# A convolution, attention and experts kernel: GpSimd splits the last expert's weights and rounds the masks, the first norm runs in two column parts, and v takes three taps outside TensorE

## The chip, the cores and the metric

The kernel runs on the 8 cores of one Trainium2 chip, one image for each core, the same weights for all. Each core has TensorE (PE, matmuls; its weight loads are listed as PEld), VectorE (DVE), ScalarE (ACT), GpSimd (POOL) and SyncE (SP, which issues most DMAs). Matmuls write to PSUM (banks `bank[0]` to `bank[7]`), all else lies in SBUF. The metric is device time in microseconds of the slowest core. Cores don't exchange data.

## The reference, cut

```
x = x + conv_attention(group_norm(x))           # (8, 128, 16, 16)
t = tokens(x)                                   # 256 tokens x 128 channels per image
t = t + window_attention(layernorm(t))
t = t + experts(layernorm(t))

conv_attention: fm = channel_layernorm(x) * g
    q, k, v = dwconv3x3(conv1x1(fm, w))         # each with its own weights
    q = softmax(q over a head's 16 channels) * scale;  k = softmax(k over pixels)
    out = conv1x1(silu(q @ (k.T @ v)), w_out)
window_attention: 16 window tokens attend to chunks of 15 tokens; each of the
    240 others to 17 neighbours and to its window token; out @ W_out + b_out
experts: weights = softmax(xf @ gate_W + gate_b); the two largest of 8 are kept (comb)
    for each of 8 experts: h = gelu(xf @ W1 + b1); y = h @ W2 + b2; out += comb * y
```

## The kernel before

Each core holds its image as one tile of 128 channels by 256 pixels (`PIX`), so nearly every step is one instruction per engine. The code is written engine by engine (`block.tensor`, `scalar`, `gpsimd`, `vector`, `sync`); each engine runs its instructions in the written order and waits on semaphores that the others raise. No scheduler moves anything: an instruction that waits holds up all that is written behind it on its engine.

**First norm** (L408 to L447 on TensorE). Fifteen products of zeros (`keep_clock`, L423) run while the data arrive. Group statistics come through L428 to L432, with one product of zeros and then four more behind them. ScalarE makes `grstd` and from it `scaled_center` (L743); L437 multiplies it with `xs` into bank 4. L439 and L440 transpose the q and k weights into bank 3, ScalarE scales them into `first_w` (L748). ScalarE squares bank 4 (L745), VectorE copies it to `xc` (L946), L443 takes the mean of the squares, ScalarE makes `rstd` (Ln, then Exp, L725 and L727), and L446 and L447 project q and k. All are 256 columns wide.

**Convolutions.** TensorE does q's nine taps and most of v's as products with diagonal matrices (`depthwise`, L454), two halves of 128 pixels each; GpSimd makes the diagonals (L877). VectorE does k's taps. Of v's nine taps the four in `VALUE_TAPS` are done outside TensorE: the first by ScalarE, three by VectorE (`value_tap`, L990), the last of which writes `v_part`; L473 adds them into v transposed. The convolution's output goes through silu into banks 3 and 7 (L503, L504).

**Second norm and attention.** ScalarE squares bank 3 (`sq2`, L782), VectorE copies it to `xc2` (L1014), then mean (L509), projections (L511, L512), `rstd2`. Score banks are first filled with masks, by products of the identity with the constants `bandmask` and `wmask` in fp32 (L500, L514, L518, L558). The value bias enters the same way, by L517 (`ones` with `bv`). L522 makes the window tokens' scores from `qwin`, L530 the local ones from ScalarE's `qpar`. ScalarE copies the values to `avn` (L810).

**Experts.** Every weight and activation of the experts is split into a rounded part (hi) and its remainder (lo) in the type fp32r, and a product is three single passes: hi with hi, lo with hi, hi with lo (`PASSES`). ScalarE rounds the weights (`high_weights`, L734), GpSimd subtracts for the lo part (`low_weights`, L886), for each of 8 experts and two layers. The last expert's two come late: ScalarE rounds them between the gelus of experts 1 and 2, GpSimd subtracts after the gate. The hidden activations: ScalarE's gelu (L844), for the two upper tiles also a rounded copy (L846); VectorE rounds the two lower ones (`high_tiles`, L1113) and subtracts (`low_tiles`, L1122). TensorE computes `hidden(e)` (L619), then `output(e - 1)` (L643), in turn; a tile has 128 of the 512 hidden units. The last expert's output (`last_output`, L656) takes all hi parts first (L667), then the lo ones (L670).

**The gate.** VectorE, ScalarE and GpSimd work out `comb` in small steps (L1137 to L1170, L898 to L911). TensorE transposes it (L703, ahead of the last output tile of expert 1), VectorE copies it (L1173), and SP writes it to HBM and reads it back broadcast over the partitions as `share`, in four loads of two experts each (L397, L400). `weigh(e)` (L1129) multiplies an output with its share; for experts 0 to 5 it is queued on VectorE between the low tiles of experts 4 to 6:

```
WEIGHED_AFTER = {(4, 0): (0,), (4, 1): (1,), (5, 0): (2,), (5, 1): (3,), (6, 0): (4,), (6, 1): (5,)}
```

The output of expert 4 and later waits for `weigh(e - 4)`, whose bank it takes. GpSimd adds the first six weighed outputs (L921), VectorE the last two (L1190), and SP stores the result.

## Time and profile before

| | |
|---|---|
| median of 3 runs | 73.45 us (73.40 to 73.57) |
| the profiled execution | 73.17 us, its slowest core's span 71.5 us |
| spans of cores 0 to 7 | 70.4, 70.2, 71.3, 71.2, 70.6, 70.9, 71.5, 71.3 us |
| busy on core 6 | PE 63.8, PEld 56.3, DVE 45.3, ACT 47.4, POOL 38.2 us |

The spans are from the first to the last instruction of a core; the time of the execution includes what lies around them. A busy TensorE is not one at its peak, since a matmul's record includes its way through the array; an fp32 product has two records, an fp32r one has one. A timeline row gives the start, the time from its first to its last moment, the engine, line and operands, and in brackets how long the engine had been idle and who ended that.

### The profile page before, as it was taken

What the parts mean: (1) busy time and instruction counts of PE and PEld (TensorE: products, weight loads), DVE (VectorE), ACT (ScalarE), POOL (GpSimd) and SP (SyncE); (2) the same over time, 40 slices, a digit from 0 to 9 for tenths busy, and PEclk for the clock granted to TensorE, in tenths of its full rate; (3) what the DMA queues carried; (4) which work ended last, traced back from release to release, by engine and by line L of the source; (5) the groups of instructions that cost most, each with busy time, mean ns of one, the idle gap of its engine ahead of it and who ended that gap; (6) DMA issues with size and microseconds to landing.
All of it is one profiled execution on the core that took longest, in us unless ns stands there. A gap on an engine that the chain in (4) does not pass through costs nothing.

```text
span 71.5 us, 1750 instructions; the slowest of 8 cores (70.2 to 71.5 us)
## 1 busy us (share of the span) xinstructions
PE 63.8 (89%) x631; PEld 56.3 (79%) x631; DVE 45.3 (63%) x122; ACT 47.4 (66%) x112; POOL 38.2 (53%) x55
## 2 busy tenths in 40 slices
PE   5999999999969999999999959999878999999900
PEld 5997576999958677787977559997868999999800
DVE  2042116788964255758863087977799598999960
ACT  3404359759669896869358879799591968769100
POOL 3908999995999715002912910077970055649000
PEclk9999999999999999999999999999999999999999
DMA  0947899999950000000000000000016860000002
GB/s 0 227 133 237 302 310 298 306 316 348 330 200 14 0 0 0 5 14 0 0 9 0 0 0 0 0 9 0 0 14 83 247 232 26 5 0 0 0 0 73
DMA packets 2780, 6.67 MB, mean 93 GB/s; under 512 B 450, under 2 KB 979, under 8 KB 2772
## 3 DMA queue, kind: packets, MB, share of 16 engines
q1 hardware_dynamic: 2480, 6.42, 29.4%
q10 hardware_dynamic: 292, 0.15, 0.8%
q8 instruction: 5, 0.08, 0.4%
q14 instruction: 3, 0.02, 0.1%
HBM read 6.43 MB, written 0.14 MB: 92 GB/s over the span
## 4 chain that ended last, share of the span: by engine, by line
PE 66%; DVE 18%; issue 5%; POOL 4%; ACT 3%; DVEq 0%
PE bank L619 9%; PE bank L643 7%; DVE hid_split_lo L1122 7%; PE bank L454 7%; PE bank L423 7%; DVE prod_y L1129 2%; PE bank L589 2%; PE bank L437 2%; PE bank L443 2%; PE bank L530 2%; PE bank L414 1%; DVE hid_split_hi L1113 1%; PE bank L564 1%; PE bank L446 1%; PE bank L447 1%
## 5 line engine op out<-in xcount | busy, mean ns | idle before, releaser
L886 POOL TENSOR_TENSOR w_split_lo<-expert,w_split_hi 128x512 fp32r<-128x512 f32 x16 | 20.5, 1305 | 11.6 <-ACT w_split_hi L734 11.6
L844 ACT ACTIVATE hid<-bank,expert 128x256 f32<-128x256 f32 x32 | 13.5, 477 | 4.7 <-PE bank L619 4.6
L1122 DVE TENSOR_TENSOR hid_split_lo<-hid,hid_split_hi 128x512 fp32r<-128x512 f32 (+1 forms) x19 | 13.8, 749 | 0.2
L619 PE MATMUL bank<-hs_split_hi,w_split_hi 128*128 128x256 f32 x32 | 9.1, 288 | 0.8 <-DVE hs_split_hi L1097 0.8
L921 POOL TENSOR_TENSOR X<-X,prod_y 128x256 f32<-128x256 f32 x6 | 5.7, 951 | 7.2 <-DVE prod_y L1129 6.8
L734 ACT ACTIVATE w_split_hi<-expert 128x512 fp32r<-128x512 f32 x16 | 9.5, 625 | 0.0
L619 PE MATMUL bank<-hs_split_hi,w_split_lo 128*128 128x256 f32 x32 | 8.9, 282 | 0.0
L643 PE MATMUL bank<-hid_split_hi,w_split_hi 128*128 128x256 f32 x28 | 8.2, 291 | 0.7 <-DVE hid_split_lo L1122 0.7
L619 PE MATMUL bank<-hs_split_lo,w_split_hi 128*128 128x256 f32 x32 | 8.8, 285 | 0.0
L643 PE MATMUL bank<-hid_split_lo,w_split_hi 128*128 128x256 f32 x28 | 8.1, 290 | 0.0
L643 PE MATMUL bank<-hid_split_hi,w_split_lo 128*128 128x256 f32 x28 | 7.9, 282 | 0.0
L619 PEld LDWEIGHTS bank<-hs_split_hi,w_split_hi 128*128 128x128 f32 x32 | 6.1, 190 | 1.1 <-POOL w_split_lo L886 1.1
L846 ACT ACTIVATE hid_split_hi<-bank,expert 128x256 fp32r<-128x256 f32 x14 | 6.8, 487 | 0.0
L619 PEld LDWEIGHTS bank<-hs_split_hi,w_split_lo 128*128 128x128 f32 x32 | 6.1, 191 | 0.0
L643 PEld LDWEIGHTS bank<-hid_split_hi,w_split_hi 128*128 128x128 f32 x28 | 5.3, 190 | 1.0 <-POOL w_split_lo L886 0.9
L423 PE MATMUL bank<-const-float32-0.0 128*128 128x256 f32 x20 | 5.3, 442 | 0.8 <-PEq L1219 0.8
L619 PEld LDWEIGHTS bank<-hs_split_lo,w_split_hi 128*128 128x128 f32 x32 | 6.0, 191 | 0.0
L454 PEld LDWEIGHTS bank<-diag,q_side 128*128 128x128 f32 x36 | 5.3, 230 | 0.7 <-POOL diag L877 0.6
L643 PEld LDWEIGHTS bank<-hid_split_lo,w_split_hi 128*128 128x128 f32 x28 | 5.3, 190 | 0.2
L454 PE MATMUL bank<-diag,q_side 128*128 128x128 f32 x36 | 5.4, 316 | 0.0
L643 PEld LDWEIGHTS bank<-hid_split_hi,w_split_lo 128*128 128x128 f32 x28 | 5.3, 191 | 0.0
L1113 DVE CAST hid_split_hi<-hid 128x512 fp32r<-128x512 f32 (+1 forms) x11 | 4.4, 398 | 1.4 <-ACT hid L844 1.4
(252 smaller groups left out, 138.8 us busy)
## 6 DMA issues: line engine op xcount, KB each, us to landing
expert<-in_expert SPq DMA_DIRECT2D x8, 514.5 KB, 11.2
share<-comb_rows SPq DMA_DIRECT2D x4, 256.0 KB, 5.6
con<-in_const SPq DMA_DIRECT2D x1, 342.0 KB, 9.7
attn_w<-in_attn SPq DMA_DIRECT2D x1, 324.0 KB, 8.6
conv_w<-in_conv SPq DMA_DIRECT2D x1, 199.0 KB, 3.7
taps_w<-in_taps ACTq DMA_DIRECT2D x1, 137.0 KB, 2.8
X<-in_x SPq DMA_DIRECT2D x1, 128.0 KB, 2.6
out<-X SPq DMA_DIRECT2D x1, 128.0 KB, 1.8
```

Source lines behind the costliest of these rows:

```text
L423: mm(P[i], zero.broadcast_to([C, C]), zero.broadcast_to([C, PIX]), start=True, stop=True)
L437: mm(P[4], scaled_center[:, :], xs[:, :], start=True, stop=True).then_inc(centered, 1)
L454: t = mm(tile(out, half), neighbours(sides[x], x, y, half), tile(diag[m], 3 * n + y), start=(n == 0 and half == 0 and y == 0), stop=(m == ...
L619: return mm(P[f], tile(w_split[e][0][a], f), hs_split[b][:, :], start=(a, b) == PASSES[0], stop=(a, b) == PASSES[-1])
L643: t = mm(P[FT + e % Y_BANKS], tile(w_split[e][1][a], f), hid_split[e % 2][b][:, f * PIX:(f + 1) * PIX], start=(f == 0 and (a, b) == PASSES ...
L734: S(w_split[e][layer][0][:, :], raw_weight(e, layer), ACT.Copy).then_inc(w_hi, 1)
L844: S(hid[e % 2][:, pixel], P[f], ACT.Gelu, bias=b1(e, f)).then_inc(gelu_done, 1)
L846: S(hid_split[e % 2][0][:, pixel], P[f], ACT.Gelu, bias=b1(e, f)).then_inc(gelu_hi, 1)
L886: G.tensor_tensor(w_split[e][layer][1][:, :], raw_weight(e, layer), w_split[e][layer][0][:, :].bitcast(F32), ALU.subtract).then_inc(w_read ...
L921: G.tensor_tensor(X2[:, :], X2[:, :], prod_y[e % Y_BANKS][:, :], ALU.add).then_inc(added, 1)
L1113: V.tensor_copy(hid_split[e % 2][0][:, part], hid[e % 2][:, part]).then_inc(hid_hi, 1)
L1122: V.tensor_tensor(low, hid[e % 2][:, part], high.bitcast(F32), ALU.subtract).then_inc(hid_lo, 1)
```

## The change

- **Last expert.** ScalarE no longer rounds its weights. GpSimd does, and subtracts, after `aqs_ready` in the attention: all of W1, and the first half of W2. The other half is used unsplit: in `last_output`, hidden tiles 2 and 3 are one fp32 product each, so ScalarE's rounded copies and VectorE's last two low tiles of this expert go.
- **Masks.** GpSimd rounds the identity and the masks to fp32r once; the four mask products become single-pass ones. The bias of v leaves TensorE: a new DMA on ScalarE's queue brings it broadcast, and VectorE adds it while it makes `avn`, in ScalarE's place.
- **First norm.** The centring product, the square, the copy, the mean and the rsqrt run on columns 0 to 143 and 144 to 255 separately. `scaled_center` and the q and k part of `first_w` go from ScalarE to VectorE; the two transposes go ahead of the centring product, and two of the four products of zeros there go.
- **v.** `VALUE_TAPS` loses tap 6; TensorE does it (two more products).
- **Second norm.** The square is VectorE's, from bank 3 and `xc2`; the order on TensorE is k projection, mean, q projection, biases.
- **Gate.** The transpose of `comb` stands behind all of expert 1's output and the first hidden tile of expert 3.

```diff
+UPPER = (HALF + 1) * HW
-            return {0: singles, NE - 1: [(0, FT // 2)] + singles[FT // 2:]}.get(e, [(0, FT // 2), (FT // 2, FT)])
+            return {0: singles, NE - 1: [(0, FT // 2)]}.get(e, [(0, FT // 2), (FT // 2, FT)])
-        VALUE_TAPS = (2, 5, 8, 6)
+        VALUE_TAPS = (2, 5, 8)
@@ tensor
+            def place_mask(dst, name, first):
+                at = CONST_AT[name][0] - CONST_AT["bandmask"][0] + first
+                return mm(dst, ident_rounded[:, :], masks[:, at:at + PIX], start=True, stop=True, skip_group_check=True)
...
-            mm(P[0], mean, sq[:, :], start=True, stop=True).then_inc(var_ready, 1)
+            mm(P[0][:, 0:UPPER], mean, sq[:, 0:UPPER], start=True, stop=True).then_inc(var_ready, 1)
+            pe.wait_ge(sq_rest, 1)
+            mm(P[1][:, UPPER:], mean, sq[:, UPPER:], start=True, stop=True).then_inc(var_rest, 1)
...
-                    for y in range(3 if (m, n) != (1, 1) else 2):
+                    for y in range(3):
...
-            for k in range(TILES):
-                mm(bank[7][:, k * C:(k + 1) * C], ones[0:1, :], bv[:, :], start=(k == 0), stop=False, skip_group_check=True)
-            mm(P[2], ident, const("wmask"), start=True, stop=False)
+            place_mask(P[2], "wmask", 0)
...
-                for f in range(FT):
+                for f in range(FT // 2, FT):
+                    pe.wait_ge(gelu_done, e * FT + f + 1)
+                    mm(acc, tile(raw_weight(e, 1), f), hid[e % 2][:, f * PIX:(f + 1) * PIX], start=False, stop=False)
+                for f in range(FT // 2):
...
@@ scalar
-            act.wait_ge(center_made, 1)
-            S(scaled_center[:, :], center, ACT.Copy, scale=grstd[:, :]).then_inc(scaled_ready, 1)
-            S(sq2[:, :], P[3], ACT.Square).then_inc(sq_ready, 1)
-            S(avn[:, :], P[7], ACT.Copy).then_inc(avn_ready, 1)
-                    if e > 0 and f >= FT // 2:
+                    if 0 < e < NE - 1 and f >= FT // 2:
-                    if e in (1, 2) and f == FT - 1:
-                        high_weights(13 + e, 14 + e)
@@ gpsimd
+            G.tensor_copy(ident_rounded[:, :], ident).then_inc(masks_ready, 1)
+            G.tensor_copy(masks[:, :], con[:, first_mask:first_mask + 2 * PIX + NW]).then_inc(masks_ready, 1)
             low_weights(2, 10)
             pool.wait_ge(aqs_ready, 1)
+            pool.wait_ge(expert_in[NE - 1], 16)
+            for layer, columns in ((0, FF), (1, FF // 2)):
+                high, low = (t[:, 0:columns] for t in w_split[NE - 1][layer])
+                G.tensor_copy(high, raw_weight(NE - 1, layer)[:, 0:columns]).then_inc(last_hi, 1)
+                pool.wait_ge(last_hi, layer + 1)
+                G.tensor_tensor(low, raw_weight(NE - 1, layer)[:, 0:columns], high.bitcast(F32), ALU.subtract).then_inc(last_ready, 1)
             low_weights(10, 2 * NE - 2)
...
-            low_weights(2 * NE - 2, 2 * NE)
@@ vector
+            V.tensor_scalar(scaled_center[:, :], center, grstd[:, :], None, ALU.mult).then_inc(scaled_ready, 1)
+            V.tensor_tensor(sq2[:, :], P[3], xc2[:, :], ALU.mult).then_inc(sq_ready, 1)
+            V.tensor_tensor(avn[:, :].rearrange("p (k c) -> p k c", c=C), P[7].rearrange("p (k c) -> p k c", c=C),
+                            value_rows[:, :].unsqueeze(1).broadcast_to([C, TILES, C]), ALU.add).then_inc(avn_ready, 1)
```

The start of TensorE's queue, from the products of zeros to q's first taps, before:

```order
L423 MATMUL bank<-const-float32-0.0 128x256 x4
L437 MATMUL bank<-xs,scaled_center 128x256
L439 MATMUL bank<-ident,taps_w 128x128
L440 MATMUL bank<-ident,taps_w 128x128
L443 MATMUL bank<-sq,mean 128x256
L446 MATMUL bank<-xc,first_w 128x256
L447 MATMUL bank<-xc,first_w 128x256
```

and with the change:

```order
L445 MATMUL bank<-ident,taps_w 128x128
L446 MATMUL bank<-ident,taps_w 128x128
L434 MATMUL bank<-const-float32-0.0 128x256 x2
L451 MATMUL bank<-xs,scaled_center 128x144
L452 MATMUL bank<-xs,scaled_center 128x112
L455 MATMUL bank<-sq,mean 128x144
L457 MATMUL bank<-sq,mean 128x112
L461 MATMUL bank<-xc,first_w 128x256
```

The transposes moved ahead of the centring product, which is now two products, as is the mean.

GpSimd's queue from the first weights to the end, before:

```order
L886 TENSOR_TENSOR w_split_lo<-expert,w_split_hi 128x512 x2
L891 COPY wn<-con 128x16
L886 TENSOR_TENSOR w_split_lo<-expert,w_split_hi 128x512 x12
L898 TENSOR_TENSOR gate_hot<-gate_eq 128x16
...
L911 TENSOR_TENSOR gate_comb<-gate_hot,gate_share 128x2x8
L886 TENSOR_TENSOR w_split_lo<-expert,w_split_hi 128x512 x2
L921 TENSOR_TENSOR X<-X,prod_y 128x256 x6
```

and with the change:

```order
L905 COPY wn<-con 128x16
L906 CAST ident_rounded<-ident 128x128
L908 CAST masks<-con 128x528
L900 TENSOR_TENSOR w_split_lo<-expert,w_split_hi 128x512 x8
L914 CAST w_split_hi<-expert 128x512
L916 TENSOR_TENSOR w_split_lo<-expert,w_split_hi 128x512
L914 CAST w_split_hi<-expert 128x256
L916 TENSOR_TENSOR w_split_lo<-expert,w_split_hi 128x256
L900 TENSOR_TENSOR w_split_lo<-expert,w_split_hi 128x512 x4
...
L934 TENSOR_TENSOR gate_comb<-gate_hot,gate_share 128x2x8
L942 TENSOR_TENSOR X<-X,prod_y 128x256 x6
```

The last expert's two subtractions moved from behind the gate into the attention, with a cast ahead of each, the second pair half as wide.

## Rows read from the trace of the kernel before

**Rows 1.** The page: the head, and part 2's row of TensorE's clock.
```profile
span 71.5 us, 1750 instructions; the slowest of 8 cores (70.2 to 71.5 us)
...
PEclk9999999999999999999999999999999999999999
```

**Rows 2.** The chain of waits: start us, length us, what.
```profile
8.76 1.19 PE bank L443 x2
...
11.66 2.50 PE bank L454 x12
14.16 0.43 PE bank L463 x2
14.59 2.69 PE bank L454 x24
```

**Rows 3.** Timeline: the first norm on core 6.
```profile
5.64 0.97 POOL L872 MEMSET q_side<- 128x290 f32 x3 [2.01 <-DVE xs L941]
...
6.46 0.40 ACT L743 ACTIVATE scaled_center<-center,grstd 128x128 f32<-128x128 f32 x1
...
7.00 1.19 PE L437 MATMUL bank<-xs,scaled_center 128*128 128x256 f32 x2
```

**Rows 4.** Timeline of core 0: TensorE's first taps of q.
```profile
11.49 1.57 PE L454 MATMUL bank<-diag,q_side 128*128 128x128 f32 x12 [0.51 <-DVE q_side L951]
```

**Rows 5.** Timeline: v's taps on TensorE and VectorE.
```profile
17.11 2.40 PE L454 MATMUL bank<-diag,v_side 128*128 128x128 f32 x20
...
19.90 0.48 DVE L990 SCALAR_TENSOR_TENSOR v_part<-v_side,conv_w,bank 128x256 f32<-128x256 f32 x1
...
20.44 0.71 PE L473 MATMUL bank<-ident,v_part 128*128 128x128 f32 x4 [0.65 <-DVE v_part L990]
```

**Rows 6.** Timeline: the second norm, the first scores, GpSimd in the attention.
```profile
25.40 0.38 ACT L782 ACTIVATE sq<-bank 128x256 f32<-128x256 f32 x1
...
28.11 1.07 ACT L792 ACTIVATE qpar<-aq,parbias,con 128x240 f32<-128x240 f32 x2 [0.55 <-DVE aq L1023]
28.26 0.34 DVE L1027 SCALAR_TENSOR_TENSOR qwin<-aq,conv_w,con 128x128 f32<-128x128 f32 x1
...
28.94 0.59 PE L522 MATMUL bank<-ak_raw,qwin 128*128 128x256 f32 x2
...
33.47 2.52 POOL L886 TENSOR_TENSOR w_split_lo<-expert,w_split_hi 128x512 fp32r<-128x512 f32 x2 [5.64 <-ACT w_split_hi L734]
```

**Rows 7.** Timeline: the gate and the first experts.
```profile
50.25 2.98 POOL L886 TENSOR_TENSOR w_split_lo<-expert,w_split_hi 128x512 fp32r<-128x512 f32 x2
50.34 0.28 PE L703 MATMUL bank<-ident,gate_comb 128*16 128x128 f32 x1 [0.50 <-POOL gate_comb L911]
50.87 2.91 DVE L1122 TENSOR_TENSOR hid_split_lo<-hid,hid_split_hi 128x512 fp32r<-128x512 f32 x2
...
53.93 0.35 PE L643 MATMUL bank<-hid_split_hi,w_split_hi 128*128 128x256 f32 x1 [0.75 <-DVE hid_split_lo L1122]
```

**Rows 8.** The chain of waits, twelve single-pass products.
```profile
57.76 1.44 PE bank L619 x12
```

**Rows 9.** The loads of the shares: min/median/max ns, first and last start us; landing.
```profile
L400 SPq DMA_DIRECT2D share<-comb_rows x4: 339/432/433, 52.3 to 53.7; - x4
...
DMA to landing us min/median/max: 5.0/5.6/6.1
```

**Rows 10.** VectorE's timeline from the first weighing to the end.
```profile
57.36 0.48 DVE L1129 SCALAR_TENSOR_TENSOR prod_y<-bank,expert,share 128x256 f32<-128x256 f32 x1
57.76 0.68 DVE L1122 TENSOR_TENSOR hid_split_lo<-hid,hid_split_hi 128x512 fp32r<-128x512 f32 x1
...
59.11 0.43 DVE L1113 CAST hid_split_hi<-hid 128x512 fp32r<-128x512 f32 x1 [0.27 <-ACT hid L844]
...
65.61 1.78 DVE L1122 TENSOR_TENSOR hid_split_lo<-hid,hid_split_hi 128x512 fp32r<-128x512 f32 x3
...
68.23 0.48 DVE L1129 SCALAR_TENSOR_TENSOR prod_y<-bank,expert,share 128x256 f32<-128x256 f32 x1
```

More of the change, by code:

```diff
@@ L149, in hybrid_kernel @@
         eps = sb("eps", C, 1)
+        ident_rounded, masks = sb("ident_rounded", C, C, dtype=F32R), sb("masks", C, 2 * PIX + NW, dtype=F32R)
         parbias = sb("parbias", C, 2)
@@ L432, in _ @@
             mm(bank[2][:, 0:1], group, gspread[:, :], start=True, stop=True).then_inc(gvar_ready, 1)
-            keep_clock(7, 4)
-            pe.wait_ge(xs_ready, 1)
-            pe.wait_ge(scaled_ready, 1)
-            mm(P[4], scaled_center[:, :], xs[:, :], start=True, stop=True).then_inc(centered, 1)
             pe.wait_ge(taps_in, 16)
@@ L477, in _ @@
             turn(bank[5], qn, TILES).then_inc(qc_ready, 1)
+            pe.wait_ge(turned_w, 1)
             pe.wait_ge(first_w_ready, 2)
@@ L499, in _ @@
             mm(P[7], context[:, :], qc[:, :], start=True, stop=True).then_inc(lin_ready, 1)
-            mm(P[0], ident, const("bandmask"), start=True, stop=True)
+            pe.wait_ge(masks_ready, 2)
+            place_mask(P[0], "bandmask", 0)
             pe.wait_ge(fold_copied, 1)
@@ L547, in _ @@
             shift_scores(0)
+            pe.wait_ge(x1_ready, 2)
             for k in range(TILES):
-                t = mm(bank[7][:, k * C:(k + 1) * C], tile(hn, k), av_w, start=False, stop=True, skip_group_check=True)
+                t = mm(bank[7][:, k * C:(k + 1) * C], tile(hn, k), av_w, start=True, stop=True)
             t.then_inc(v_proj, 1)
@@ L557, in _ @@
             pe.wait_ge(aq_ready, 1)
-            mm(bank[5][:, 0:FEA], ident, const("wmask")[:, NW:], start=True, stop=False)
+            place_mask(P[5], "wmask", NW)
             pe.wait_ge(pl_ready, 1)
@@ L698, in _ @@
             hidden(2)
-            for f in range(FT - 1):
-                output_tile(1, f)
+            output(1)
+            hidden_tile(3, 0)
             pe.wait_ge(gate_step, GATE_STEPS)
             transpose(bank[7][0:TILES * NE, 0:C], gt["comb"][:, :], ident).then_inc(combT_ready, 1)
-            output_tile(1, FT - 1).then_inc(y_done, 1)
-            for e in range(3, NE):
+            for f in range(1, FT):
+                hidden_tile(3, f)
+            output(2)
+            for e in range(4, NE):
                 hidden(e)
@@ L720, in _ @@
             act.dma_start(gate_b[:, :], gate_b_d.partition_broadcast(C)).then_inc(gate_b_in, 16)
+            act.dma_start(value_rows[:, :], bv_d.partition_broadcast(C)).then_inc(value_rows_in, 16)
             def rsqrt(k, out, src):
                 act.wait_ge(var_ready, k + 1)
-                S(out[:, :], src, ACT.Ln, bias=eps[:, :]).then_inc(log_ready, 1)
+                S(out, src, ACT.Ln, bias=eps[:, :]).then_inc(log_ready, 1)
                 act.wait_ge(log_ready, k + 1)
-                S(out[:, :], out[:, :], ACT.Exp, scale=-0.5).then_inc(rstd_ready, 1)
+                S(out, out, ACT.Exp, scale=-0.5).then_inc(rstd_ready, 1)
             def high_weights(first, last):
@@ L740, in _ @@
             S(grstd[:, :], glog[:, :], ACT.Exp, scale=-0.5).then_inc(grstd_ready, 1)
-            act.wait_ge(grstd_ready, 1)
-            act.wait_ge(center_made, 1)
-            S(scaled_center[:, :], center, ACT.Copy, scale=grstd[:, :]).then_inc(scaled_ready, 1)
             act.wait_ge(centered, 1)
-            S(sq[:, :], P[4], ACT.Square).then_inc(sq_ready, 1)
-            act.wait_ge(turned_w, 1)
-            act.wait_ge(conv_in, 16)
-            S(first_w[:, 0:2 * C], P[3], ACT.Copy, scale=col("gain")).then_inc(first_w_ready, 1)
-            rsqrt(0, rstd, P[0])
+            S(sq[:, 0:UPPER], P[4][:, 0:UPPER], ACT.Square).then_inc(sq_ready, 1)
+            act.wait_ge(centered_rest, 1)
+            S(sq[:, UPPER:], P[2][:, UPPER:], ACT.Square).then_inc(sq_rest, 1)
+            rsqrt(0, rstd[:, 0:UPPER], P[0][:, 0:UPPER])
+            act.wait_ge(var_rest, 1)
+            S(rstd[:, UPPER:], P[1][:, UPPER:], ACT.Ln, bias=eps[:, :]).then_inc(log_rest, 1)
+            act.wait_ge(log_rest, 1)
+            S(rstd[:, UPPER:], rstd[:, UPPER:], ACT.Exp, scale=-0.5).then_inc(rstd_rest, 1)
             def side_copies(sides, ready):
@@ L832, in _ @@
             high_weights(13, 14)
-            rsqrt(2, rstd3, P[4])
+            rsqrt(2, rstd3[:, :], P[4])
             nc.scalar.preload_act_table_set("gelu_and_others")
```

73 lines of the change are left out of this document (45 added, 28 removed).

## The prediction

> **What bounds the kernel now.** Read the page's head first [rows 1]: the span is 71.5 us. Then read the chain of waits in order of time. It runs through TensorE for the first norm and the first convolutions [rows 2], through VectorE for the softmaxes of the convolution stage, where TensorE waits for v's taps [rows 5], through TensorE again in the attention, through the gate's small steps and a VectorE queue in the first experts [rows 7], and through VectorE at the very end [rows 10]. The question is where TensorE waits, and where it does work that it need not do. Two things are to be seen besides. First, TensorE runs at two paces. In the chain, 12 records of line 454 take 2.50 us and 24 later ones 2.69 us, 0.21 and 0.11 us each [rows 2]; the row PEclk reads 9 in both stretches [rows 1], so the pace of the records tells the level (1.2, then 2.4 GHz) and not that row. On core 6 the pace doubles near 13.9 us; on core 0 it had doubled before its L454 began, whose 12 records take 1.57 us [rows 4]. Second, the time is that of the slowest core, and core 6, with the late doubling, is it.
>
> All times below are of the trace of before unless said; a gain at one place shifts what follows. The profiled execution took 73.17 us (1.67 more than its span), 0.28 under the median of 73.45.
>
> **First norm.** L437 started at 7.00 because `scaled_center` left ScalarE at 6.86 [rows 3]. VectorE does it now; its nearest row is qwin, also 128x128, 0.34 against 0.40 us [rows 3, 6], so L437 starts 0.05 to 0.1 earlier. Today a 256-column product holds TensorE 0.85 us at the low pace, twice L463's 0.43 (L443 is 1.19 with its drain) [rows 2], its whole result is squared, and only then comes the next. With parts of 144 and 112 columns (0.48 and 0.37 us), the square of the first part runs beside the second product. I get: L437's successor ready in parts at 7.7 and 8.05, squares at 8.0 and 8.35, the two mean products 8.0 to 8.9, q and k products to 10.6, L454 at about 10.7 where the chain has it at 11.66 [rows 2]. The two rsqrt parts end at 10.05 and do not hold it. The two transposes that stood behind L437 lie in the wait for ScalarE's statistics now, in place of two of four keep_clock products. So the work comes 0.9 us sooner; but if the pace still doubles at 13.9, the time won is spent on work at half pace, and what remains after it is 0.45 us. Bounds: 0.1 if VectorE's small steps are held by GpSimd's memsets and the parts overlap badly, 0.9 if the doubling moves along; I take 0.45, the case in which nothing about the clock changes.
>
> The memsets are a matter of their own: `scaled_center` now reads and writes SBUF while GpSimd runs seven memsets from 5.64, 0.32 us each [rows 3]. Two engines on SBUF do hinder each other here: VectorE's pair of subtractions at 50.87, beside GpSimd's pair from 50.25, took 2.91 us, where one alone takes 0.68 [rows 7, 10]. The Trainium skill, SBUF — State Buffer, section "SBUF: two separate sides", says that the two engines share one pair of ports, that whichever starts first holds it for its whole instruction, and that the other is blocked. By that rule this step could wait out one memset, some 0.3 us, and the sum below would be 0.15 us smaller after the halving.
>
> **Value taps.** VectorE drops one of four taps, the last, 0.48 us long, of which some 0.04 overlap its neighbour [rows 5], so `v_part` is done 0.44 earlier, at 19.95. TensorE gets two products more, two records each at 0.11 us, the pace of L454 at the high level [rows 2]: 0.44 us. Its ten products of v are issued by 19.35 (2.40 us from 17.11 with the drain of the last) [rows 5], so the twelve by 19.8, and the two transposes of ek by 20.0, where L473 started at 20.44 [rows 5]. Gain 0.42: both sides arrive within 0.05 us of each other, and TensorE is next late.
>
> **Second norm and scores.** The square goes from ScalarE, which began it at 25.40 behind a table load and ended at 25.78 [rows 6], to VectorE behind the copy xc2. The product that both read is done at 24.9; two VectorE steps in a row of 0.42 to 0.48 end at 25.75 to 25.85. Gain between 0 and 0.1, I take 0.05. The mask products, exact fp32 of 256 columns at 0.43 us at the high pace (L463) [rows 2], become single-pass ones; 12 of those take 1.44 us, 0.12 each [rows 8]. Where this matters is before L522: qwin was there at 28.60, but TensorE was in the masks and the bias of v and started L522 at 28.94 [rows 6]. Now L522 waits for qwin alone, 28.66. The score blocks behind it then wait for ScalarE's qpar, which ends at 29.18 [rows 6], so they too come 0.28 earlier and no more. Gain 0.28. Part is given back: adding the value bias (avn) moves from ScalarE to VectorE, ahead of the sums of the softmax, one step of about 0.35 us; VectorE's weights come 0.22 earlier instead of 0.28. So the attention carries 0.05 + 0.22 = 0.27. Between 29.4 and 33.4 GpSimd, idle for 5.64 us before its subtraction at 33.47 [rows 6], splits the last expert: two casts and two subtractions. No row shows its cast; each lies between a memset's 0.32 and a subtraction's 1.49 [rows 3, 7], together 3.0 to 4.5 us. Up to 4 us nothing waits; above, later subtractions slip, whose readers are two experts away. Its casts of the identity and the masks have cover too: their first reader stands behind the context product, far later. Cost 0, bound 0.3.
>
> **Experts.** Three edits meet. (a) The transpose of the gate's result, for which TensorE stood idle at 50.34 [rows 7], goes behind one more output tile and one hidden tile: 0.48 us of work, just what the wait was. (b) GpSimd's last two subtractions, 2.98 us from 50.25, leave; the two VectorE subtractions beside them took 2.91 us for the 1.36 of two undisturbed ones [rows 7, 10], and TensorE, which waited for the second, went on at 53.93 after 0.75 us without work [rows 7]. TensorE's work from 48.5 (the start of expert 1's output) to the end of expert 2's is 36 single-pass products and the transpose, 4.45 us; it would end at 53.05 where it ended at 54.7: 1.65 us earlier. (c) But VectorE's next step is weighing expert 0, at 57.36 [rows 10], and the share rows that it reads were issued at 52.3 and land 5.0 us later, at 57.3 [rows 9]. They hang on the gate, which doesn't move. So VectorE waits there, TensorE's output of expert 4 waits for it, and of the 1.65 nothing is left at 57.36. From there VectorE goes on without a pause: what it had idle before the cast at 59.11 (0.27 us, and 0.08 of start) falls away, and the casts of experts 5 to 7 come 0.35 earlier [rows 10]. VectorE's queue, not TensorE, is the bound from here on.
>
> **End.** For the last expert, three subtractions (1.78 us from 65.61) become one of about 1.08 [rows 10]. TensorE does 4 single-pass products, 2 exact ones of 0.43 and 2 single-pass ones, 1.58 us against 1.44, and it starts when the cast ahead of these subtractions is there, 65.25, ends at 67.0. VectorE meanwhile weighs expert 6, adds, and weighs expert 7 at 67.2 where it was 68.23 [rows 10]. So experts and end give 1.03: 0.35 + 0.70, rounded by the queue.
>
> **Sum.** 0.45 + 0.42 + 0.27 + 1.03 = 2.17 us. 73.17 - 2.17 = 71.0; on the median 73.45 - 2.17 = 71.28. I take 71.2.
>
> **Rivals.** (1) The forecast, 70.6 to 71.8; chance 0.56.
> (2) More: the pace doubles sooner because TensorE has fewer gaps before 10.6 (another 0.45), or the share rows land sooner, which frees up to 1.3 us between (c) and the end. For it: core 0 doubled before 11.5 with almost the same timeline [rows 4]. Against: GpSimd's adds and VectorE's queue are still there. 69.8 to 70.6; 0.14.
> (3) Less: the norm in parts gives nothing (six more instructions of ScalarE and VectorE with fixed costs and memsets in the way), and GpSimd in the attention holds VectorE or is late with its own subtractions. 2.17 - 0.45 - 0.3 = 1.4, less 0.3 if the last expert's weights come late: 71.8 to 73.2; 0.20.
> (4) No change, within 0.2%: the wait for the shares takes back all of the experts' part and the end's; then still 1.1 remain, so the norm must fail too. 0.03.
> (5) Slower: the clock. The change takes away two keep_clock products and cuts products into pieces with gaps between. If TensorE stays at the low pace, the records of L454 after 14.16 (2.69 and 2.40 us) [rows 2, 5] and what follows take twice as long; each us of delay of the doubling costs half a us. It decides from a doubling 4.3 us later than now, after 18.2 us; at 19.5 it is 73.45 + 0.6 = 74.0. The same happens if the clock falls again later. Against it: the products from 8.0 us on stand closer than now. 0.07. The Trainium skill, TensorE: Matmul & The Clock Gate, Part 1, says that the throttled state is the default and that activity releases it, which speaks against taking keep_clock products out; core 0 and core 6, alike in work and apart in pace, show that this norm stands near the edge [rows 2, 4].
>
> **Range and chances.** (1) with the near parts of (2) and (3): 70.4 to 72.4 leaves out about 2 in 10. A run of this kernel tells about 0.2% from no change. Faster 0.90, within 0.2% 0.03, slower 0.07.
>
> **What would show it.** In the trace of after: L454's first record near 10.7, pace doubled near 14 on the slowest core; no wait of TensorE before the v_part product over 0.1; the first of the score blocks right behind qpar; VectorE's two subtractions of expert 2 at 0.68 each; a wait of VectorE for the DMA of the shares of 1 to 2 us ahead of the first weighing, and TensorE idle about 0.5 ahead of expert 4's output; one subtraction after the last cast. It is wrong if the share wait is absent, if the doubling is not near 14 us, or if the last expert's split on GpSimd takes over 4 us.

## The result and the profile after

The changed kernel is slower: 74.81 us (median of 4 runs, 73.86 to 76.73) against 73.46 us, a ratio of 1.018 with the 95% interval [1.0144, 1.0218]. The profiled execution took 74.94 us, 1.74 more than its span. In some runs of these kernels the cores of one die run at a lower clock for part of the time; the ratios are made without such runs.

From the page of the kernel after: the head, the granted clock, what the DMA engines moved, and the chain's shares. Of the kernel before, the page's row on what the DMA engines moved follows, and its line on the expert loads.

```profile
span 73.2 us, 1745 instructions; the slowest of 8 cores (69.3 to 73.2 us)
...
PEclk9999999999995599999999999999999999999999
...
GB/s 1 239 113 179 271 200 146 240 303 279 299 310 243 135 25 0 0 4 4 9 0 0 9 0 0 0 0 9 0 0 5 201 338 38 9 0 0 0 0 72
...
PE 56%; DMA 22%; DVE 7%; ACT 5%; SPq 4%; issue 2%; DVEq 0%
```

```profile
GB/s 0 227 133 237 302 310 298 306 316 348 330 200 14 0 0 0 5 14 0 0 9 0 0 0 0 0 9 0 0 14 83 247 232 26 5 0 0 0 0 73
...
expert<-in_expert SPq DMA_DIRECT2D x8, 514.5 KB, 11.2
```

Compare the two rows GB/s (a row has 40 slices of the span). The DMA engines moved 200 and 146 GB/s in slices 6 and 7, where they had moved 310 and 298; the loads go on for two slices more; and DMA is 22% of the chain that ended last. In slices 13 and 14 (22.0 to 25.6 us) TensorE's granted clock is half (1.2 GHz), where that row of before reads 9 [rows 1]. The chain of the kernel after in order of time (start us, length us, what), core 7:

```profile
3.79 15.94 DMA expert<-in_expert
19.75 1.15 ACT w_split_hi L754 x2
20.91 0.28 ACT bank L787
...
22.28 1.23 PE bank L488 x4
...
30.00 0.48 ACT rstd L745
```

And its waits (engine, line, for what: us in total, times, longest us), and its DMA issues (KB each, median us to landing):

```profile
ACT w_split_hi L754 <- DMA expert<-in_expert: 4.3, 2, 2.5
...
DVE qsum L1023 <- ACT bank L787: 3.2, 1, 3.2
...
PE bank L420 <- ACT ek L789: 2.6, 1, 2.6
```

```profile
expert<-in_expert SPq DMA_DIRECT2D x8, 514.5 KB, 16.3
...
value_rows<-in_bv ACTq DMA_DIRECT2D x1, 64.0 KB, 12.6
```

The weights of the experts land 16.3 us after their issue (11.2 on the slowest core before). ScalarE rounds them between its steps of the convolution stage, in program order, so a late load holds the softmax's exponentials behind it; VectorE waits for their sums, TensorE waits 2.6 us for `ek`, and runs at the low level soon after: the product of `v_part` takes 1.23 us from 22.28, against 0.71 from 20.44 [rows 5]. All eight cores show a ScalarE wait for these loads, 0.7 to 4.3 us; before, none did. The one thing that the change adds to the loads is `value_rows`: 64 KB into 128 partitions, 512 bytes to each, all read from the one row that holds v's bias.

### The profile page after: what moved, and what is told of

Same layout as the page of the kernel before. It is cut to its first block, busy times and chain, and to the rows that moved or that the text cites. A ratio compares the mean times of both kernels' runs of the same rounds, so it can differ in the third digit from the quotient of the medians.

```text
span 73.2 us, 1745 instructions; the slowest of 8 cores (69.3 to 73.2 us)
## 1 busy us (share of the span) xinstructions
PE 63.6 (87%) x627; PEld 56.4 (77%) x627; DVE 44.0 (60%) x124; ACT 45.0 (61%) x107; POOL 39.2 (53%) x59
## 4 chain that ended last, share of the span: by engine, by line
PE 56%; DMA 22%; DVE 7%; ACT 5%; SPq 4%; issue 2%; DVEq 0%
DMA expert<-in_expert 22%; PE bank L634 16%; PE bank L661 15%; PE bank L420 2%; PE bank L604 2%; PE bank L488 2%; PE bank L544 2%; ACT w_split_hi L754 2%; ACT rstd L745 1%; PE bank L579 1%; SPq L399 1%; PE bank L685 1%; PE bank L499 1%; PE bank L495 1%; ACT rstd L747 1%
## 5 line engine op out<-in xcount | busy, mean ns | idle before, releaser
L900 POOL TENSOR_TENSOR w_split_lo<-expert,w_split_hi 128x512 fp32r<-128x512 f32 x14 | 17.4, 1269 | 6.8 <-ACT w_split_hi L754 6.8
L1155 DVE TENSOR_TENSOR hid_split_lo<-hid,hid_split_hi 128x512 fp32r<-128x512 f32 (+1 forms) x17 | 11.5, 693 | 0.2
L754 ACT ACTIVATE w_split_hi<-expert 128x512 fp32r<-128x512 f32 x14 | 8.4, 620 | 4.3 <-DMA expert<-in_expert 4.3
L862 ACT ACTIVATE hid_split_hi<-bank,expert 128x256 fp32r<-128x256 f32 x12 | 5.8, 484 | 0.0
L469 PEld LDWEIGHTS bank<-diag,q_side 128*128 128x128 f32 x36 | 4.5, 200 | 0.7 <-POOL diag L891 0.7
L434 PEld LDWEIGHTS bank<-const-float32-0.0 128*128 128x128 f32 x18 | 4.2, 331 | 0.8 <-issue 0.8
## 6 DMA issues: line engine op xcount, KB each, us to landing
expert<-in_expert SPq DMA_DIRECT2D x8, 514.5 KB, 16.3
```

The source lines that it names most:

```text
L434: mm(P[i], zero.broadcast_to([C, C]), zero.broadcast_to([C, PIX]), start=True, stop=True)
L469: t = mm(tile(out, half), neighbours(sides[x], x, y, half), tile(diag[m], 3 * n + y), start=(n == 0 and half == 0 and y == 0), stop=(m == ...
L754: S(w_split[e][layer][0][:, :], raw_weight(e, layer), ACT.Copy).then_inc(w_hi, 1)
L862: S(hid_split[e % 2][0][:, pixel], P[f], ACT.Gelu, bias=b1(e, f)).then_inc(gelu_hi, 1)
L900: G.tensor_tensor(w_split[e][layer][1][:, :], raw_weight(e, layer), w_split[e][layer][0][:, :].bitcast(F32), ALU.subtract).then_inc(w_read ...
L1155: V.tensor_tensor(low, hid[e % 2][:, part], high.bitcast(F32), ALU.subtract).then_inc(hid_lo, 1)
```

## Experiments

Each kernel is timed beside the kernel before, and its ratio is to that. There are three groups, with medians of before of 73.33, 73.29 and 73.33 us; the third, on another chip than the first two, holds the loads from one and from four rows of the constants, v's taps and the better version.

**The load behind the others.** SyncE issues it after the expert loads; this kernel is "the late-rows kernel" below.

```diff
-            act.dma_start(value_rows[:, :], bv_d.partition_broadcast(C)).then_inc(value_rows_in, 16)
                 sp.dma_start(expert[e][:, :], expert_d[e]).then_inc(expert_in[e], 16)
+            sp.dma_start(value_rows[:, :], bv_d.partition_broadcast(C)).then_inc(value_rows_in, 16)
```

> The changed kernel with one edit: the broadcast load of the value bias (value_rows, 128 rows of 512 bytes, all read from one row in HBM) is issued by SyncE behind the eight expert loads and not by ScalarE ahead of them. Theory A (this early load slows the expert loads, and late weights hold ScalarE): the median landing of the expert loads comes back from 14.9 to 16.3 us to about 11.3 us, no wait of ScalarE for an expert load over 0.3 us, and a time of 70.8 to 71.8 us, ratio to the kernel before 0.965 to 0.978. Theory B (the expert loads are late for another reason of the changed kernel, such as GpSimd's casts or the other order of the first norm): landing stays at 14 to 16 us and the ratio stays near 1.018.

Measured: 71.49 us (70.94 to 71.64), ratio 0.9747 [0.9706, 0.9788]. The place of one load is worth 3.3 us, and decides the sign of the change. The expert loads land after 11.4 us (median of the cores), against 14.9 in the changed kernel. One core of eight, core 7, still shows a wait of ScalarE for them, 1.3 us, where at most 0.3 was expected; there they land after 13.0 us, as on one core of the kernel before.

**No such load.** The late-rows kernel without it; v's bias goes back onto TensorE and the copy of `avn` onto ScalarE.

> The changed kernel with the value bias as before: no value_rows load at all, TensorE's two bias products into bank 7, ScalarE copies avn. Theory A: expert loads as before the change, and a time within 0.3 us of the one with the late load, on its slower side because TensorE does 0.3 us of products ahead of the scores: 71.0 to 72.0 us, ratio 0.967 to 0.980. Theory B: ratio near 1.018.

Measured: 71.45 us (70.53 to 75.99), ratio 0.9745 [0.9702, 0.9787], the same as the load behind the others. By time, the addition of the bias on VectorE, for which the load was added, is worth nothing that can be told. The traces show that it costs 0.44 us in the attention. The late-rows kernel, core 6; the kernel before, core 6; this kernel, core 0:

```profile
31.36 0.42 DVE L1092 TENSOR_TENSOR avn<-bank,value_rows 128x256 f32<-128x256 f32 x1 [0.92 <-PE bank L565]
...
31.70 0.41 DVE L1073 TENSOR_REDUCE lsum<-bank 128x8 f32<-128x256 f32 x1
```

```profile
41.25 0.42 DVE L1097 TENSOR_TENSOR hs_split_hi<-bank,rstd 128x256 fp32r<-128x256 f32 x1 [3.02 <-ACT rstd L727]
```

```profile
20.05 0.61 PE L488 MATMUL bank<-ident,v_part 128*128 128x128 f32 x4
...
31.39 0.42 DVE L1077 TENSOR_REDUCE lsum<-bank 128x8 f32<-128x256 f32 x1 [0.81 <-ACT bank L824]
...
40.41 0.42 DVE L1130 TENSOR_TENSOR hs_split_hi<-bank,rstd 128x256 fp32r<-128x256 f32 x1 [3.02 <-ACT rstd L749]
```

Count from the product of `v_part` to the experts' first step, the cast `hs_split_hi`. It is 20.81 us before (20.44 [rows 5] to 41.25), 20.80 in the late-rows kernel (19.91 to 40.71, both rows below) and 20.36 with the bias on TensorE (20.05 to 40.41); the other cores of each trace agree within 0.02, but for one at 20.91. The addition waits 0.92 us for the product of the values, and VectorE's sum for the softmax (`lsum`) stands behind it: it starts 11.79 us after the product of `v_part` (31.70 - 19.91), and 11.34 after it without the addition (31.39 - 20.05). That the time doesn't show these 0.44 us has a cause in this one execution: on its two slowest cores, 0 and 1, VectorE waited 1.2 us for the share rows, and the last weighing came 16.79 and 16.81 us after the gate's transpose, where it comes after 16.20 without that wait.

**The load alone, in five forms.** Each is the kernel before with one unused load at the place of the change, right behind that of `gate_b` on ScalarE's queue.

```diff
             act.dma_start(gate_b[:, :], gate_b_d.partition_broadcast(C)).then_inc(gate_b_in, 16)
+            act.dma_start(value_rows[:, :], bv_d.partition_broadcast(C)).then_inc(value_rows_in, 16)
```

> The kernel before with one addition: the same broadcast load of the value bias on ScalarE's queue, at the same place as in the changed kernel; nothing uses the data, VectorE only waits for it ahead of its reciprocal in the attention. Theory A: expert loads land at a median of 14 to 16 us instead of 11.2, ScalarE waits 1 to 4 us for them on the slowest core, 75.5 to 77 us, ratio 1.03 to 1.05. Theory B: ratio 1.00, landing 11.2 us.

> As the kernel before with the added load, but the 64 KB come from 128 different rows of the constants (512 bytes of each row of 1.4 KB... so the same number of packets of the same size, at 128 addresses). Theory A1 (what hurts is that 8 cores read one row 128 times over): landing 11.3 us, ratio 1.00 to 1.005. Theory A2 (what hurts is 64 KB in 128 small packets on a second queue at that time): ratio as with the broadcast, 1.03 to 1.05.

> The kernel before with a load of the same 512 byte row into 32 partitions instead of 128, on ScalarE's queue at the same place, its result not used in the computation. With 128 partitions the same load cost 2.7 us at the least (76.17 against 73.46) and held the expert loads to a landing of 14 to 16 us. If reads of one row wait for each other, a quarter of the reads holds the other loads for a quarter of the time: landing at about 12 us, ScalarE hardly waits, 73.4 to 74.0. If a broadcast source alone is what hinders (its descriptors in a form of their own, whatever their number), landing is 14 to 16 us again and the time above 75.

> The kernel before with an extra load, not used in the computation, at the same place of ScalarE's queue as in the other two: 64 KB into 128 partitions, all 128 rows of 512 bytes read from one row of the large constants tensor, where the earlier one read the small tensor of v's bias. If reads of one and the same row are the cause, whatever the tensor: the expert loads land after 14 to 16 us, 75.5 to 78.5. If the small tensor was the cause (its place in memory, its single row as a tensor of its own), the load behaves like the one from 128 rows: landing 11 to 12.6 us, 73.3 to 73.8.

> As the run from one row of the constants, but the 128 reads go in turn to four rows, 32 to each, in one load of the same size and number of packets. If reads of one row hold each other, it is the number of reads per row that counts, and 32 per row cost nothing with 32 partitions: landing 11 to 12.6 us and 73.2 to 74.2. If a source that repeats is what matters, whatever its rows: landing 14 to 16 us, above 75.5.

Measured (landing: the median over the eight cores of the expert loads' median, and its range):

| added load | reads per row | its landing us | expert landing us | time us | ratio |
|---|---|---|---|---|---|
| none (before) | - | - | 11.2 (10.8 to 13.0) | 73.3 | 1 |
| bias row, 128 partitions | 128 | 10.9 to 12.9 | 14.5 (13.7 to 16.7) | 78.28 (76.17 to 79.03) | none |
| one row of the constants, 128 | 128 | 9.4 to 11.5 | 13.3 (11.3 to 14.2) | 74.99 | 1.022 [1.0172, 1.0268] |
| four rows of the constants, 128 | 32 | 8.6 to 10.1 | 12.1 (11.7 to 13.1) | 73.40 | 0.9994 [0.9961, 1.0027] |
| 128 rows of the constants | 1 | 8.7 to 9.8 | 12.4 (10.8 to 12.8) | 73.44 | 1.0027 [0.9988, 1.0065] |
| bias row, 32 partitions, 16 KB | 32 | 6.6 to 8.7 | 11.5 (10.8 to 12.1) | 73.20 | 1.0003 [0.9971, 1.0034] |

For the bias row no ratio is given, since its six runs scatter over 2.9 us; its fastest is still 2.8 us above before. The traces of the two loads with 128 reads of one row, and so their landings, are of the slowest runs of their kernels (79.03 and 76.55 us). That of the bias row has the chain of the changed kernel, on its slowest core (waits):

```profile
ACT w_split_hi L736 <- DMA expert<-in_expert: 4.7, 1, 4.7
...
PEld bank L415 <- ACT ek L771: 4.2, 1, 4.2
```

The two loads that differ only in how many rows the 128 reads go to, one and then four, on core 5 of each:

```profile
expert<-in_expert SPq DMA_DIRECT2D x8, 514.5 KB, 14.2
```

```profile
expert<-in_expert SPq DMA_DIRECT2D x8, 514.5 KB, 11.9
```

What follows: it is neither the bytes, nor the count of packets, nor ScalarE's queue, since 64 KB in the same packets from four or 128 rows cost nothing. Nor is it a repeating source as such: 32 reads of a row are free in both forms. 128 reads of one row, made on all eight cores at about the same time, hold the other loads, from either tensor. Whether one core's reads would do it alone was not tried. The row of the constants was expected at 75.5 us or more if the tensor didn't matter, at 73.8 or less if it alone did; 74.99 lies between. The bias row, a tensor of its own, costs more than a row of the constants, 2.8 us or more against 1.7; why is open. The damage is not in proportion to the landing either: at 12.1 and 12.4 us ScalarE waits on one and on two cores, by 1.1 us at most; at 13.3 it waits on seven, up to 3.8 us in all.

**The parts of the change, each undone in the late-rows kernel.** First the norm in two column parts: both products, squares and copies whole again.

> The late-rows kernel (71.49 us) with the first norm's two products, squares, copies and rsqrt undivided again, the rest as it is. The prediction's own term (parts worth 0.9 us in time, 0.45 after the halving by the low pace) expects 71.9 to 72.0. The rival from the trace of the late-rows kernel, in which the second mean product starts 0.1 us sooner than before and the q side image is ready 0.02 us later, because two more rounds of ScalarE and VectorE steps stand in the same chain: 71.3 to 71.6, no difference that a measurement tells.

Measured: 71.57 us (71.12 to 77.81), ratio 0.976 [0.9685, 0.9835]: not told apart from 71.49 by time. In the traces it is. The late-rows kernel, timeline of core 6:

```profile
5.86 0.97 POOL L886 MEMSET q_side<- 128x290 f32 x3 [2.21 <-DVE xs L962]
...
6.68 0.55 DVE L967 TENSOR_SCALAR scaled_center<-center,grstd 128x128 f32<-128x128 f32 x1 [0.68 <-ACT grstd L760]
...
7.37 0.82 PE L452 MATMUL bank<-xs,scaled_center 128*128 128x144 f32 x2 [0.37 <-DVE scaled_center L967]
...
8.66 0.82 PE L456 MATMUL bank<-sq,mean 128*128 128x144 f32 x2
...
11.60 1.62 PE L470 MATMUL bank<-diag,q_side 128*128 128x128 f32 x6
```

The same with the norm whole, core 2, and then the first tap of the kernel before, core 6:

```profile
7.19 1.19 PE L452 MATMUL bank<-xs,scaled_center 128*128 128x256 f32 x2 [0.37 <-DVE scaled_center L957]
...
11.77 1.46 PE L466 MATMUL bank<-diag,q_side 128*128 128x128 f32 x9
```

```profile
11.58 2.58 PE L454 MATMUL bank<-diag,q_side 128*128 128x128 f32 x12
```

From the first product to the first tap: 4.23 us in parts (11.60 - 7.37), 4.58 whole (11.77 - 7.19), and 4.58 in the kernel before (core 6: 7.00 [rows 3] to 11.58). The parts are worth 0.35, where the forecast's 0.9 leaves 0.8 or more for them. They gain 0.47 up to the first mean product (1.29 us after the first product, 8.66 - 7.37, against 1.76 before, 8.76 [rows 2] - 7.00) and give 0.12 back behind it (2.94 us from there to the first tap, against 2.82): the second mean product and the q and k products still follow at the low pace.

**`scaled_center` back on ScalarE.**

```diff
+            S(scaled_center[:, :], center, ACT.Copy, scale=grstd[:, :]).then_inc(scaled_ready, 1)
...
-            V.tensor_scalar(scaled_center[:, :], center, grstd[:, :], None, ALU.mult).then_inc(scaled_ready, 1)
```

> The late-rows kernel with scaled_center back on ScalarE (0.40 us there before). In the trace of the late-rows kernel VectorE's step took 0.55 us, 6.68 to 7.23, beside GpSimd's memsets. If SBUF sharing with the memsets is what it pays, ScalarE's step ends by 7.0, the first product starts 0.2 to 0.35 us earlier than 7.37, and at half value by the pace the time is 71.3 to 71.45. If the place of the step doesn't matter (ScalarE's own queue gives the same delay back), the product starts at 7.3 to 7.4 and the time stays 71.4 to 71.6.

Measured: 71.11 us (70.79 to 71.7), ratio 0.9736 [0.9673, 0.9799]. It is below the late-rows kernel as expected, by more than the 71.3 to 71.45 forecast, but the two intervals overlap and time alone doesn't separate them. The step on its core 7, and then core 1 of the late-rows kernel:

```profile
6.48 0.40 ACT L763 ACTIVATE scaled_center<-center,grstd 128x128 f32<-128x128 f32 x1
```

```profile
5.97 0.31 DVE L967 TENSOR_SCALAR scaled_center<-center,grstd 128x128 f32<-128x128 f32 x1 [0.60 <-ACT grstd L760]
6.14 0.44 POOL L886 MEMSET kpad<- 128x324 f32 x1
...
6.42 0.48 PE L452 MATMUL bank<-xs,scaled_center 128*128 128x144 f32 x2 [0.59 <-DVE scaled_center L967]
```

On the cores at the low pace, in every trace of the late-rows kernel and its variants, VectorE's step takes 0.54 or 0.55 us and ends 2.95 us after the statistics (the end of VectorE's `mv`); ScalarE's takes 0.40 and ends 2.80 after them. On core 1 VectorE's step came at another moment between the memsets and took 0.31, and there the next memset is the longer one, 0.44 against 0.36 on core 0. By these traces the memsets cost the step some 0.23 us and turn a gain of 0.09 into a loss of 0.15; no run took the memsets away. With ScalarE's step the first tap starts 7.17 us after the statistics, with VectorE's 7.33, in the kernel before 7.52.

**v's taps.** `VALUE_TAPS` is (2, 5, 8, 6) again.

> The late-rows kernel with v's fourth tap back on VectorE and its two products off TensorE. The prediction priced the change at 0.42 us, so 71.9 by it. The trace of the late-rows kernel has the product of v_part 0.37 earlier at its start and 0.63 at its end, where TensorE no longer starts from a standstill: by that 72.0 to 72.15. A rival says that the softmax of the convolution stage on VectorE and ScalarE takes the gain back before the second norm: then 71.4 to 71.7.

Measured: 71.94 us (71.31 to 72.17), ratio 0.9806 [0.9767, 0.9844]: 0.45 us above 71.49, though the two intervals overlap. Late-rows kernel (core 6), then this one (core 5), both at the low pace until about 14 us:

```profile
17.01 2.84 PE L470 MATMUL bank<-diag,v_side 128*128 128x128 f32 x24
...
19.36 0.39 DVE L1018 SCALAR_TENSOR_TENSOR v_part<-v_side,conv_w,bank 128x256 f32<-128x256 f32 x1
...
19.91 0.61 PE L489 MATMUL bank<-ident,v_part 128*128 128x128 f32 x4
```

```profile
16.76 2.40 PE L470 MATMUL bank<-diag,v_side 128*128 128x128 f32 x20
...
20.09 0.71 PE L489 MATMUL bank<-ident,v_part 128*128 128x128 f32 x4 [0.65 <-DVE v_part L1018]
```

The traces settle it. From v's first tap to the product of `v_part` it is 2.90 us with three taps (19.91 - 17.01), 3.33 with four (20.09 - 16.76), and 3.33 in the kernel before (20.44 - 17.11 [rows 5]); all cores of each trace show the same, but for core 7 of the late-rows kernel, which waits for a load. So the three taps give 0.43 us, and TensorE no longer waits for `v_part`.

Further on in the late-rows kernel, core 6: the second norm's root, the first product of the scores, the experts' first step.

```profile
25.98 0.47 ACT L745 ACTIVATE rstd<-bank,eps 128x256 f32<-128x256 f32 x1 [0.40 <-PE bank L526]
...
28.09 0.67 PE L537 MATMUL bank<-ak_raw,qwin 128*128 128x256 f32 x2 [0.65 <-DVE qwin L1056]
...
40.71 0.42 DVE L1130 TENSOR_TENSOR hs_split_hi<-bank,rstd 128x256 fp32r<-128x256 f32 x1 [3.02 <-ACT rstd L747]
```

**The last expert.** Its weights split by ScalarE and GpSimd among the first experts again, and three subtractions at the end; the gate's transpose stays where the change puts it.

```diff
-            for layer, columns in ((0, FF), (1, FF // 2)):
...
+            low_weights(2 * NE - 2, 2 * NE)
```

> The late-rows kernel with the last expert split as before the change: ScalarE's two casts and GpSimd's two subtractions among the first experts, four low pieces at the end; the gate's transpose stays at its new place. The prediction priced what this undoes at 0.70 for the end and, for the rest, took the wait for the share rows as the end of the gain: so 72.2 to 72.5 by it. The rival, from the trace of the late-rows kernel, where the share rows landed 3.8 us after their issue and TensorE never stopped: VectorE's two subtractions of expert 2 take 2.9 us again instead of 1.3 beside GpSimd's two, that delay goes through to the end along with the three subtractions there: 72.8 to 73.3.

Measured: 72.76 us (72.28 to 73.12), ratio 0.9935 [0.9904, 0.9965], just under the range of the rival. This part is worth 1.27 us, the largest. The late-rows kernel, core 6, and the landing of its share rows:

```profile
49.88 0.27 PE L721 MATMUL bank<-ident,gate_comb 128*16 128x128 f32 x1
...
50.40 1.27 DVE L1155 TENSOR_TENSOR hid_split_lo<-hid,hid_split_hi 128x512 fp32r<-128x512 f32 x2
...
55.74 0.48 DVE L1162 SCALAR_TENSOR_TENSOR prod_y<-bank,expert,share 128x256 f32<-128x256 f32 x1 [0.34 <-DMA share<-comb_rows]
...
63.78 1.11 DVE L1155 TENSOR_TENSOR hid_split_lo<-hid,hid_split_hi 128x512 fp32r<-128x512 f32 x1
...
66.08 0.48 DVE L1162 SCALAR_TENSOR_TENSOR prod_y<-bank,expert,share 128x256 f32<-128x256 f32 x1 [0.26 <-PE bank L689]
```

```profile
L407 SPq DMA_DIRECT2D share<-comb_rows x4: 338/432/434, 51.9 to 53.2; - x4
...
DMA to landing us min/median/max: 3.8/4.9/5.7
```

With the last expert late, core 7:

```profile
50.01 2.98 POOL L899 TENSOR_TENSOR w_split_lo<-expert,w_split_hi 128x512 fp32r<-128x512 f32 x2
50.16 0.27 PE L718 MATMUL bank<-ident,gate_comb 128*16 128x128 f32 x1
...
50.68 2.87 DVE L1150 TENSOR_TENSOR hid_split_lo<-hid,hid_split_hi 128x512 fp32r<-128x512 f32 x2
...
52.00 0.35 PE L659 MATMUL bank<-hid_split_hi,w_split_hi 128*128 128x256 f32 x1 [0.49 <-DVE hid_split_lo L1150]
...
65.38 1.78 DVE L1150 TENSOR_TENSOR hid_split_lo<-hid,hid_split_hi 128x512 fp32r<-128x512 f32 x3
...
68.00 0.48 DVE L1157 SCALAR_TENSOR_TENSOR prod_y<-bank,expert,share 128x256 f32<-128x256 f32 x1
```

Counted from the gate's transpose, the last weighing comes after 16.20 us in the late-rows kernel (66.08 - 49.88), 17.84 here (68.00 - 50.16), and 17.89 in the kernel before (50.34 [rows 7] to 68.23 [rows 10]). But the transpose has another place in the queue before. Counted from the experts' first step it is 25.37 (66.08 - 40.71), 26.99 (68.00 - 41.01) and 26.98 (68.23 - 41.25). So the split gives 1.62 on these cores, and the new place of the transpose alone nothing: the half microsecond that TensorE no longer waits there, it waits for VectorE's pair of subtractions instead (0.49 at 52.00).

The changed kernel on core 5, its first weighing:

```profile
57.66 0.48 DVE L1162 SCALAR_TENSOR_TENSOR prod_y<-bank,expert,share 128x256 f32<-128x256 f32 x1 [1.70 <-DMA share<-comb_rows]
```

The wait for the share rows that the prediction forecast, 1 to 2 us, is there on four of the changed kernel's eight cores (1.2 to 1.7 us) and 0.6 on a fifth; on three there is none, its slowest core among them. It goes with when the rows land: the median of a core's four loads is 3.7 to 5.6 us there. Counted from the gate's transpose, the last weighing comes after 16.2 us on cores with a wait of 0.6 or none, and after 16.7 to 17.2 on the four others, so the wait takes back 0.5 to 1.0 of the 1.62.

**A better version.** The late-rows kernel with `scaled_center` on ScalarE and the load of `gate_b`, also 128 reads of one row, of 16 bytes each, behind the expert loads too.

> The late-rows kernel with scaled_center back on ScalarE, and the load of gate_b (16 bytes of one row into each of 128 partitions), too, moved from the start to SyncE's queue behind the expert loads. With scaled_center alone on ScalarE the first convolution starts 0.16 us sooner after the statistics (7.17 against 7.33 us) and the time was 71.11 us median. If the 128 early reads of one address cost something even at 16 bytes each, the first loads land sooner and the time is 70.4 to 70.9. If they are too short to hold anything, 71.0 to 71.4, no difference to the kernel with scaled_center alone.

Measured: 71.15 us (70.87 to 71.47), ratio 0.9687 [0.9645, 0.9728]. It beats the kernels before and after the change, and can't be told from the one with `scaled_center` alone (71.11, ratio 0.9736): 128 reads of 16 bytes cost nothing that was measured.

The masks and the second norm's new order were not undone by themselves.

## Why the prediction was wrong

It forecast 71.2 us and put 0.07 on slower; 74.81 came. The step that failed is one that it does not have. It priced every engine instruction of the bias's move (adding it on VectorE, 0.35 us), and gave no price to the load that the move needs. With that load behind the others, the rest of its argument is tested on its own, and its time would have been near: 71.49 us against 71.2.

- **The missing term: the load of `value_rows`.** Cost 3.3 us, by the first experiment. The page of before had what it takes to see the danger, though not its size: expert loads landing 11.2 us after issue, and ScalarE taking them in order among the softmax's steps. The Trainium skill, DMA: Bandwidth & Descriptors, section "Issuing engines are not separate DMA queues", says that transfers started by different engines share the same 16 DMA engines and interleave. The traces agree that a load on ScalarE's queue can hold SyncE's (landing 11.2 to 14.5 us); that the row it reads, and not its 64 KB, makes the cost is what the forms of the load above show.
- **First norm, 0.45: too high.** From the statistics to the first tap the late-rows kernel gains 0.19 us on cores at the low pace (7.52 to 7.33), of which half remains if the pace doubles at the same time; the first tap is at 11.60, not 10.7. Two errors: the parts save 0.35 where 0.8 or more was counted, and `scaled_center` on VectorE loses 0.15 where 0.05 to 0.1 was to be gained. The second is the case that the prediction had set beside its sum. The Trainium skill, SBUF — State Buffer, section "SBUF: two separate sides", says that whichever of the two engines starts first holds the shared ports for its whole instruction. The estimate of 0.3 us is near the 0.23 (0.54 against 0.31) of the traces; the value taken in the sum left it out.
- **Value taps, 0.42: right.** The traces have 0.43, the time 0.45. `v_part` ends at 19.75 (forecast 19.95), and the product starts 0.53 sooner than at 20.44 [rows 5], of which 0.10 had come in with v's first tap.
- **Second norm and attention, 0.27: nothing left.** The product of the scores comes 8.18 us after that of `v_part` (28.09 - 19.91), where it was 8.50 (28.94 [rows 6] - 20.44); with four taps it is 8.29, so 0.21 of this is the second norm's and the masks', against 0.05 + 0.28 forecast. Behind the scores the addition of the bias on VectorE takes 0.44 back, where the prediction priced it at 0.06. It priced the step's length, and not its wait for the product of the values, behind which the sums of the softmax then stand.
- **Experts and end, 1.03: too low without the wait for the shares, near with it.** The pair of subtractions took 1.27 us instead of 2.91, as forecast. On core 6 of the late-rows kernel the first share rows landed 3.8 us after their issue and not 5.0, VectorE waited 0.34 us instead of 1 to 2, and the gain went through to the end with the two subtractions saved there: 1.62. That is a condition of rival (2). On the cores with a wait of 1.2 to 1.7 us, 0.6 to 1.1 of it is left. GpSimd's split of the last expert took 3.1 us (3.0 to 4.5 forecast) and held nobody.
- **The sum.** On core 6 the last weighing comes 2.15 us sooner in the late-rows kernel (66.08 against 68.23): 0.10 up to v's first tap, 0.43 from there to the product of `v_part`, 0.01 to the experts' first step, 1.61 from there. By time it is 1.84 (73.33 - 71.49); this execution, 70.94 us, was the fastest of six. That the total came near 2.17 is in part luck: the norm and the attention were forecast too high, the experts too low.
- **The rival for slower, 0.07.** It named a falling clock, and the clock did fall, near 22 us, on core 7, the slowest. But the cause it gave, the two keep_clock products taken out, is not it: with the same two gone, no core of the late-rows kernel shows such a fall, and the clock fell near there on four cores of the kernel before with all four and the load added. On core 7 the fall came after TensorE's wait of 2.6 us for `ek`. Such a wait is not enough by itself: core 4 of the changed kernel waited 2.4 us, and its product of `v_part` still took 0.71 us.

How the loss divides on core 7, against core 6 of the late-rows kernel: the `v_part` product starts 2.4 us later (22.28 and 19.91) and takes 0.6 more at the low level, the second norm's root starts 4.0 later (30.00 and 25.98), and the spans differ by 4.0. All of it arises before 30 us.

## What to carry to other kernels

Price every load that a change adds, however small: by what is in flight beside it, by who waits for that in program order, and by how often one row is read. A row wanted in all 128 partitions is better loaded when the large loads are done, or read from several copies; moving a step off an engine is not worth a load at the start if the step was hidden. A step moved onto another engine must be priced with what it waits for, since all that stands behind it there waits too, and one moved beside another engine's run of memsets with a wait for one of them.

## What the runs showed that was not expected

- 128 reads of one 512-byte row, by each of eight cores, lowered what the DMA engines moved (310 and 298 GB/s to 200 and 146 in two slices, on the slowest cores before and after) and moved the landing of the expert loads by 2 to 3 us. The same reads over four rows left 174 to 275 and 208 to 312 GB/s in those slices, by core, and moved the landing by 0.9 us.
- A landing later by about 1 us (11.2 to 12.4) was free, by 2 us (13.3) it cost 1.7 us, by 3 us 2.8 us or more: the loads have about 1 us of cover, and behind it ScalarE's order, TensorE's wait and the clock add up.
- Some cores run the first norm at the high pace (product of 144 columns 0.48 us for both passes instead of 0.82) and others don't, in one execution of one kernel: core 1 of the late-rows kernel starts its first taps at 10.32 us, core 6 at 11.60, and their spans are 67.1 and 69.2. The time is that of a core without it.
